# A woven convolution, quantiser and two norms: norms by matrix products in place of turned rows, a shorter quantiser, new orders

**Profiler page.** The page is one execution under the profiler, slowest core; times in us unless marked ns, Lnnn a source line. Parts: engine busy times, 40 slices in busy tenths (PEclk is TensorE's granted clock), DMA queues, the critical chain, the costliest instruction groups (busy, mean ns, idle before and its releaser), DMA issues. The chain is left out here.

```text
span 1790.1 us, 32267 instructions
## 1 busy us (share of the span) xinstructions
PE 1419.9 (79%) x10068; PEld 1300.8 (73%) x10068; DVE 982.7 (55%) x2751; ACT 792.4 (44%) x2112; POOL 527.9 (29%) x707
## 2 busy tenths in 40 slices
PE   3899989999947999547999988986565767369991
PEld 2899989999937999524899977986344634368880
DVE  7554557886435345346555663432565676554562
ACT  4211134444338777345444454753453443454440
POOL 2300037765143555410000012333100000446645
PEclk7899999999978999869999999898678969689995
DMA  7100001111103534100000001232022010024442
GB/s 233 37 1 1 3 13 28 27 27 51 81 32 114 169 107 110 53 15 1 1 0 1 1 12 32 68 93 60 12 58 57 1 71 0 31 77 125 128 117 73
DMA packets 102526, 95.00 MB, mean 53 GB/s; under 512 B 12616, under 2 KB 94164, under 8 KB 100960
## 3 DMA queue, kind: packets, MB, share of 16 engines
q1 hardware_dynamic: 90080, 64.27, 11.8%
q0 software_dynamic: 12288, 28.73, 5.9%
HBM read 46.42 MB, written 36.70 MB: 46 GB/s over the span
## 5 line engine op out<-in xcount | busy, mean ns | idle before, releaser
L1281 POOL DMA_INDIRECT slots<-U,m_slot_at x180 | 175.6, 976 | 437.4 <-DVE m_slot_at L1196 272.5
L1022 PE MATMUL m_pre<-m_xg,m_own 128*128 128x128 f32 x1888 | 257.4, 281 | 20.5 <-ACT m_h L1112 7.7
L1022 PEld LDWEIGHTS m_pre<-m_xg,m_own 128*128 128x128 f32 x1888 | 236.4, 197 | 25.0 <-issue 23.8
L1112 ACT ACTIVATE m_h<-m_pre,m_own 128x128 f32<-128x128 f32 x572 | 163.9, 377 | 59.0 <-PE m_pre L1022 51.1
L1538 PE MATMUL at_mixed<-at_v,at_probs 128*128 128x130 f32 x1296 | 178.2, 276 | 3.1 <-DVE at_normed L1636 2.3
L1538 PEld LDWEIGHTS at_mixed<-at_v,at_probs 128*128 128x128 f32 x1296 | 173.4, 192 | 7.6 <-ACT at_probs L1600 3.6
L1600 ACT ACTIVATE at_probs<-at_scores 128x384 f32<-128x384 f32 x216 | 104.9, 490 | 146.6 <-PE at_scores L1554 144.1
L1613 DVE TENSOR_REDUCE at_peaks<-at_sampled 128x1 f32<-128x512 f32 (+1 forms) x180 | 112.9, 636 | 59.3 <-PE at_sampled L1521 58.8
L1290 POOL DMA_INDIRECT U<-results,m_slot_at x108 | 103.5, 958 | 131.2 <-DMA results<-m_y 67.3
L1034 PE MATMUL m_out<-out_a,m_h 128*128 x744 | 100.2, 279 | 0.2 <-issue 0.2
L1049 PE MATMUL m_turned<-params_sb,U 128*128 128x128 f32 x108 | 23.4, 338 | 90.7 <-DVE U L1266 61.2
(11 more groups left out here) (384 smaller groups left out, 3484.2 us busy)
## 6 DMA issues: line engine op xcount, KB each, us to landing
m_x_in<-slots SPq DMA_DIRECT2D x62, 256.0 KB
results<-m_y SPq DMA_DIRECT2D x62, 256.0 KB
slots<-zeros SPq DMA_DIRECT2D x3, 2048.0 KB, 15.7
l_queries<-l_parts SPq DMA_DIRECT2D x256, 18.0 KB, 1.8
slots<-U,m_slot_at POOLq DMA_INDIRECT x180
dc_down_high<-dc_f_high POOLq DMA_DIRECT2D x8, 312.0 KB, 5.4
dc_down_low<-dc_f_low POOLq DMA_DIRECT2D x8, 312.0 KB, 9.2
X<-in_x SPq DMA_DIRECT2D x4, 576.0 KB, 5.3
```

The costliest lines, as they stand in the source:

```text
L1022: last = pe.matmul(pre[n % 2][:, c * 128:(c + 1) * 128], own[n % RING][:, c * 128:(c + 1) * 128], xg[n % RING][:, :], start=True, stop=True)
L1112: last = act.activation(h[n % HELD][:, c * 128:(c + 1) * 128], pre[n % 2][:, c * 128:(c + 1) * 128], act_func, bias=own[n % RING][:, HID + ...
L1281: pool.indirect_dma_start(slots[b], bass.IndirectOffsetOnAxis(ap=slot_at[b][k][:, n:n + 1], axis=0), tokens[b][:, n, :], None).then_inc(la ...
```

**Starting point.**

| what | us |
|---|---|
| median of 3 runs | 1795.23 |
| lowest, highest | 1794.48, 1795.85 |
| the profiled execution's own time | 1791.83 |
| its span | 1790.1 |
| PE busy | 1419.9 (79%) |
| DVE busy | 982.7 (55%) |
| ACT busy | 792.4 (44%) |
| POOL busy | 527.9 (29%) |

**Task.**

```
x = x + _L2_conv_ref(_ln_c(x), ...)      # here: from f on
t = _to_tokens(x)
t = t + _L2_ffn_ref(_ln_t(t), ...)
x = _from_tokens(t, x)
x = x + _L3_conv_ref(_ln_c(x), ...)      # here: only _ln_c(x)

# L2 conv: f = relu(conv_w x + conv_b); y1 = 5x5 and y2 = 3x3 (dilated 2) depthwise
#          filters made from the image means; out = fuse_w [y1; y2] + fuse_b
# L2 ffn
weight_bin = jnp.sign(weight - jnp.mean(weight))
effective_weight = (weight + (weight_bin - weight)) * jnp.mean(jnp.abs(weight))
y = jnp.dot(x, effective_weight) + bias
q = jnp.round(jnp.clip(y, -1.0, 1.0) * 7.0) / 7.0
return y + (q - y)
# both norms: (v - mean over the 128 channels) / sqrt(var + eps)
```

**Patch.** Both norms no longer turn the tile. TensorE multiplies it by a centring matrix (the identity less 1/128), ScalarE squares and copies the result, TensorE sums the squares over the channels with a matrix of ones, ScalarE takes the square root of the mean with eps, VectorE takes the reciprocal and multiplies. The quantiser has four VectorE operations in place of six, all in place. The shifted copies of f (`down_high`, `down_low`) hold both images, so the transfers for the second image no longer wait for the first image's convolution. The first image's features use four PSUM banks in place of two, the clears of the padding are waited for at a later point, and every planned time comes from one table.

```diff
+PLAN = {
+    "prepare": (0.0, 1.25, 2.02, 2.79, 5.9, 6.67, 20.59, 23.87, 27.87, 32.85, 36.3, 38.55),
...
+    "conv_first": (21.77, 24.52, 33.5, 39.2, 43.6, 48.0, 53.85, 62.55, 69.8, 77.05, 84.3, 90.65),
+    "conv_second": (29.45, 31.25, 36.95, 42.0, 46.4, 50.8, 60.95, 68.2, 75.45, 82.7, 92.75, 97.9),
...
+    "rec": ((48.93, 51.66, 57.46, 60.63, 66.16, 73.41, 80.66, 87.91, 92.57, 99.82, 105.59, 109.34), (69.44, 76.69, 83.94, 91.19, 98.44, 103.59, 107.34, 110.72, 112.47, 114.84, 116.84, 119.96)),
+    "mul": ((50.0, 52.19, 57.99, 61.7, 66.69, 73.94, 81.19, 88.44, 93.64, 101.51, 106.41, 110.16), (70.88, 77.51, 84.76, 92.01, 99.26, 104.41, 108.16, 111.54, 113.91, 115.66, 117.37, 120.49)),
...
-        down_high, down_low = (s.sb(n, [128, H, PF], F32R) for n in ("down_high", "down_low"))
+        down_high, down_low = (s.sb(n, [128, B * H, PF], F32R) for n in ("down_high", "down_low"))
...
-            return product if t < TB and t % 2 else pre
+            return (pre, product, norms[0].centred, norms[0].spread)[t % 4] if t < TB else pre
...
-            def turns(m):
-                for t in range(NT):
-                    yield turn_at[m][t]
+            def centre(m):
+                for t in range(NT):
+                    yield at["cent"][m][t]
...
+                    pe.matmul(rows48(norms[m].centred[:, 0:T]), centring[:, :], tile(X, t), start=True, stop=True).then_inc(centred_rows[m], 1)
+
+            def spreads(m):
+                for t in range(NT):
+                    yield at["var"][m][t]
+                    pe.wait_ge(squares_ready[m], t + 1)
                     if t >= 1:
-                        pe.wait_ge(stored[m], t)
-                    for j in range(CH):
-                        last = pe.transpose(norms[m].back[:, j * 128:(j + 1) * 128], norms[m].normed[t % 2][:, j, :], P("identity"))
-                    last.then_inc(turned_back[m], 1)
...
+                        pe.wait_ge(root_ready_of[m], t)
+                    pe.matmul(norms[m].spread[:, 0:T], P("ones"), norms[m].squared[t % 2][:, :], start=True, stop=True).then_inc(spread_ready[m], 1)
...
+                    act.activation(norms[m].squared[t % 2][:, :], norms[m].centred[:, 0:T], ACT.Square).then_inc(squares_ready[m], 1)
...
+                    act.activation(norms[m].apart[t % 2][:, :], norms[m].centred[:, 0:T], ACT.Copy).then_inc(apart_ready[m], 1)
...
+                    act.activation(norms[m].inverse[t % 2][:, :], norms[m].spread[:, 0:T], ACT.Sqrt, bias=eps[:, m:m + 1], scale=1.0 / C).then_inc(root_ready_of[m], 1)
...
             def quantise():
                 for t in range(NT):
-                    u, done = t % 2, t // 2 * 5
-                    for k in range(6):
...
-                            dve.tensor_scalar(level[u][:, :, :], level[u][:, :, :], ROUND, 1.0 / 7.0, ALU.subtract, ALU.mult).then_inc(rounding[u], 1)
-                        elif k == 3:
-                            dve.tensor_tensor(level[u][:, :, :], level[u][:, :, :], y[u][:, :, :], ALU.subtract).then_inc(rounding[u], 1)
-                        elif k == 4:
-                            dve.tensor_tensor(level[u][:, :, :], level[u][:, :, :], y[u][:, :, :], ALU.add).then_inc(rounding[u], 1)
-                        else:
-                            dve.tensor_tensor(tile(X, t), tile(X, t), level[u][:, :, :], ALU.add).then_inc(ffn_added, 1)
...
+                    dve.tensor_scalar(y[u][:, :, :], y[u][:, :, :], ROUND, None, ALU.subtract).then_inc(rounding[u], 1)
+                    yield at["q3"][t]
+                    dve.wait_ge(rounding[u], done + 3)
+                    dve.scalar_tensor_tensor(tile(X, t), y[u][:, :, :], 1.0 / 7.0, tile(X, t), ALU.mult, ALU.add).then_inc(ffn_added, 1)
+
+            def inverses(m):
+                for t in range(NT):
+                    yield at["rec"][m][t]
+                    dve.wait_ge(root_ready_of[m], t + 1)
+                    dve.reciprocal(norms[m].inverse[t % 2][:, :], norms[m].inverse[t % 2][:, :]).then_inc(inverted[m], 1)
+
+            def products(m):
+                for t in range(NT):
+                    yield at["mul"][m][t]
+                    dve.wait_ge(inverted[m], t + 1)
+                    dve.wait_ge(apart_ready[m], t + 1)
+                    dve.tensor_tensor(out_tile(m, t), rows48(norms[m].apart[t % 2][:, :]), rows48(norms[m].inverse[t % 2][:, :]), ALU.mult).then_inc(normed[m], 1)
...
-                        if b > 0 and n == 0:
-                            pool.wait_ge(conv_ready, TB)
                         for j in range(4):
-                            pool.dma_start(target[j * CM:(j + 1) * CM, :, :], source[0:CM, b * PF + j:b * PF + j + H, :]).then_inc(moved, 16)
+                            pool.dma_start(target[j * CM:(j + 1) * CM, b * H:(b + 1) * H, :], source[0:CM, b * PF + j:b * PF + j + H, :]).then_inc(moved, 16)
```

More of the change, by code:

```diff
@@ L1684, in __init__ @@
         self.XP, self.diagonal, self.gain, self.shift = XP, diagonal, gain, shift
+PLAN = {
+    "prepare": (0.0, 1.25, 2.02, 2.79, 5.9, 6.67, 20.59, 23.87, 27.87, 32.85, 36.3, 38.55),
+    "take_act": (0.77, 2.59, 4.41, 6.45, 8.27, 10.09, 21.36, 24.64, 31.27, 33.62, 37.07, 39.32),
+    "take_dve": (5.2, 5.9, 6.6, 7.3, 8.0, 8.7, 21.69, 26.55, 28.64, 34.31, 37.07, 39.37),
+    "conv_first": (21.77, 24.52, 33.5, 39.2, 43.6, 48.0, 53.85, 62.55, 69.8, 77.05, 84.3, 90.65),
+    "conv_second": (29.45, 31.25, 36.95, 42.0, 46.4, 50.8, 60.95, 68.2, 75.45, 82.7, 92.75, 97.9),
+    "conv_added": (31.25, 35.55, 38.75, 46.21, 49.38, 52.75, 63.1, 70.26, 78.07, 85.32, 94.55, 100.89),
+    "product": (53.1, 57.35, 60.2, 66.75, 74.0, 81.25, 88.5, 95.75, 100.9, 103.75, 107.55, 111.37),
[5 rows of a table added]
+    "cent": ((35.6, 45.7, 52.4, 56.65, 59.5, 66.05, 73.3, 80.55, 87.8, 95.05, 100.2, 104.5), (58.1, 65.35, 72.6, 79.85, 87.1, 94.35, 99.5, 103.05, 106.85, 109.97, 113.64, 116.94)),
+    "sq": ((36.45, 46.55, 53.25, 57.5, 60.4, 67.36, 74.61, 81.86, 89.11, 96.36, 101.51, 105.49), (59.24, 66.2, 73.45, 80.7, 87.95, 95.2, 100.35, 104.33, 107.73, 110.82, 114.49, 117.79)),
+    "cp": ((38.23, 47.21, 53.91, 58.16, 62.06, 69.1, 76.35, 83.6, 90.85, 98.1, 103.25, 108.31), (60.98, 66.86, 74.11, 81.36, 88.61, 95.86, 101.01, 106.07, 109.39, 112.22, 115.15, 118.45)),
+    "var": ((41.3, 50.1, 55.95, 58.8, 64.65, 71.9, 79.15, 86.4, 89.95, 97.2, 102.35, 106.15), (67.5, 74.75, 82.0, 89.25, 96.5, 101.65, 105.2, 108.3, 110.67, 112.18, 115.15, 118.45)),
+    "root": ((43.15, 50.95, 56.8, 59.82, 65.5, 72.75, 80.0, 87.25, 91.35, 98.6, 103.75, 107.15), (68.52, 75.77, 83.02, 90.27, 97.52, 102.67, 106.57, 109.89, 111.52, 113.3, 116.0, 119.3)),
+    "rec": ((48.93, 51.66, 57.46, 60.63, 66.16, 73.41, 80.66, 87.91, 92.57, 99.82, 105.59, 109.34), (69.44, 76.69, 83.94, 91.19, 98.44, 103.59, 107.34, 110.72, 112.47, 114.84, 116.84, 119.96)),
+    "mul": ((50.0, 52.19, 57.99, 61.7, 66.69, 73.94, 81.19, 88.44, 93.64, 101.51, 106.41, 110.16), (70.88, 77.51, 84.76, 92.01, 99.26, 104.41, 108.16, 111.54, 113.91, 115.66, 117.37, 120.49)),
+    "round": (11.91, 40.69),
+    "flow": (14.45, 43.23),
+    "sec": (14.45, 43.73),
+    "fil": (17.43, 46.83),
+    "fr": (19.61, 49.01),
+    "fl": (20.59, 50.56),
+    "gmm": 5.28,
+    "g": 6.15,
+    "kern": 9.4,
+    "w1": 22.93,
+    "w2": 26.62,
+    "w3": 27.79,
+    "w4": 28.37,
+    "w5": 31.87,
+    "bn": 23.95,
+    "bnr": 32.43,
+    "bn2": 32.81,
+}
@@ L1687 @@
 class Norm:
     def __init__(self, **parts):
-        self.rows, self.stats, self.normed, self.turned, self.back, self.scale, self.shift, self.small = (
-            parts[n] for n in ("rows", "stats", "normed", "turned", "back", "scale", "shift", "small"))
+        self.centred, self.spread, self.apart, self.squared, self.inverse = (parts[n] for n in ("centred", "spread", "apart", "squared", "inverse"))
 def convolved_tail(nc, P, XN, X, padded):
@@ L1706, in convolved_tail @@
     CM = 32
-    GROUPS = ((0, 1, 2), (3, 4, 5), (6, 7, 8), (9, 10), (11,))
-    RING = 6
-    PITCH = 7.5
     EPS = (1e-5, 1e-6)
[L1711 to L1731, removed]
+    at = PLAN
     with Stage(nc, "dc") as s:
@@ L1748, in convolved_tail @@
         y = [s.sb(f"y{u}", [128, TR, W]) for u in range(2)]
-        level = [s.sb(f"level{u}", [128, TR, W]) for u in range(2)]
+        centring, eps = s.sb("centring", [128, C]), s.sb("eps", [128, 2])
         conv = [s.ps(f"conv{u}") for u in range(2)]
         pre, product = s.ps("pre"), s.ps("product")
[L1752 to L1756, removed]
+        norms = [Norm(centred=s.ps(f"centred{m}"), spread=s.ps(f"spread{m}"), apart=[s.sb(f"apart{m}{u}", [128, T]) for u in range(2)],
+                      squared=[s.sb(f"squared{m}{u}", [128, T]) for u in range(2)], inverse=[s.sb(f"inverse{m}{u}", [128, T]) for u in range(2)]) for m in range(2)]
+        bias_ps, g_ps, totals_ps = norms[1].spread, conv[0], norms[0].centred
         zeroed, step, mean_ready, g_pre, g_ready, bias_pre, pre_ready, act_taken, dve_taken, kernels_ready = map(
```

(148 more changed lines are left out.)

44 lines of the change are left out of this document (15 added, 29 removed), and 5 rows, old and new, of the table PLAN.

**Forecast.** The prediction took VectorE's work to bound the changed stage from the first normalised tile: about 49 us before it, 94 of work, 9 for stalls and end, about 152 for 172; 1795 - 19 = 1776, likeliest 1777, range 1766 to 1790.

**After the run.** The kernel now needs 1.3% less time.

| | before | after |
|---|---|---|
| median, us | 1795.03 (1793.28 to 1797.38, 6 runs) | 1771.46 (1767.12 to 1773.38, 6 runs) |
| ratio, 95% interval | | 0.9865 (0.9852 to 0.9878) |
| profiled execution, its own time, us | 1791.83 | 1771.95 |
| its span, us | 1790.1 | 1770.2 |
| the stage, first matmul to the next stage's first, us | 172.6 | 147.1 |

The ratio is a gain of 24 us. The two profiled spans differ by 19.9 us only, because in this profile the stage starts at 1295.2 us in place of 1290.2; other profiles of this study start it anywhere from 1291.4 to 1296.5. So the stage is compared by its own length, which fell by 25.5 us.

A forecast was written before the change was run, and what follows sets the result against it.

The forecast's parts named there:

- hand-overs between short operations: In the 172 us stage before, no single engine was the bound: VectorE busy 108.9, TensorE 106.7, ScalarE 82.3, the rest hand-overs.
- VectorE's work would rise, from 109 to 133 us: In the stage, VectorE would lose 50.2 us of old operations and get 74.7 us of new products and reciprocals.
- a reciprocal costs by its columns: On VectorE, 24 reciprocals of 128x384 at 2553 ns each, 61 us; one of 36 columns takes 378 ns.
- from the first normalised tile on the time would be VectorE's: Planned slots before products were about half a microsecond, too short for the reciprocals, so VectorE's work would set the time.
- 49 us would pass until the first reciprocal and 94 us of work lie behind it: In the stage, about 49 us to the first reciprocal, then some 94 us of VectorE work, 24 x 2.55 of it reciprocals.
- no wait for the first image's shifted copies would be left: At the stage's start, the new order would need no wait for the first image's taps; part of the 49 us.
- the 9 us added for stalls, the last tile's chain and the end: In the stage, 9 us on top of the 49 and 94 us, for stalls, the last tile's chain and the end.
- VectorE's queue would have few stalls: On VectorE after the change, few stalls, since each input is planned several operations ahead.
- The other side: VectorE blocked before operations awaiting other reciprocals: 2 us of stall per tile, 24 us in all, 1800 us; slower had 0.08.
- the convolution would start 2 to 3 us earlier: At the stage's start, the new order would start the convolution 2 to 3 us earlier; part of the 49 us.

**Why the prediction held, and where it was off.**

The change makes the kernel 24 us faster (ratio 0.9865, interval 0.9852 to 0.9878; 1795.03 to 1771.46 us). The main cause is the new order, which keeps VectorE in work: with all new operations but the old order the kernel took 1793.03 us (0.998), so about 21 of the 24 us are the order's once the operations are the new ones. Whether a new order would have won as much with the old operations no run shows. The mean granted TensorE clock, 0.76 before and 0.87 after, is not the cause: with the new operations in the old order it was 0.86. What each variant's stage is made of, from the stretches of its profile (idle is length less busy):

| kernel | stage, us | VectorE busy | VectorE idle |
|---|---|---|---|
| before | 172.6 | 108.9 | 63.7 |
| before, quantiser of four operations | 164.9 | 96.3 | 68.6 |
| new operations, old order | 171.6 | 131.1 | 40.5 |
| the same, second norm's reciprocal and product moved | 163.1 | 134.4 | 28.7 |
| after | 147.1 | 130.3 | 16.9 |
| after, quantiser of six operations | 161.2 | 143.6 | 17.6 |
| after, reciprocals replaced by multiplications | 119.1 | 81.0 | 38.1 |

Point by point:

- That hand-overs between short operations and no one engine bounded the stage before: right as far as the trace shows it. VectorE was idle 63.7 of 172.6 us, 35.5 of it waiting for turned rows copied by ScalarE. With the quantiser of four operations put into the kernel before, VectorE had 12.6 us less work and the stage was 7.7 us shorter, so its work was paid in part, though it was idle over a third of the time.
- That VectorE's work would rise, from 109 to 133 us: right, it rose to 130.3, some 3 us less than forecast. The 24 reciprocals cost 61.1 us, the 24 products 13.2; their durations were read from operations of the same shape in the trace before and came out within 0.01 us.
- That a reciprocal costs by its columns: right, 2546 ns for 384. The Trainium skill's page "VectorE: DVE Perf Modes", under "First, the fixed hardware budget", says that the reciprocal runs as an iterated hardware divide with a repeat count of 8. The traces agree that it is no ordinary elementwise operation: the multiplication put in its place took 357 ns. If the eight repeats were eight cycles a column, the slope would be larger than it is: (2553 - 378) / (384 - 36) = 6.25 ns a column, which is six cycles at the 0.96 GHz that the page gives under "Specifications".
- That from the first normalised tile on the time would be VectorE's: right. It was busy 92.0 of the 94.2 us from there on; with the old six-operation quantiser put back VectorE had 13.4 us more work and the stage was 14.1 us longer; with the reciprocals replaced by multiplications (the norms then divide by nothing) the kernel fell to 1742.13 us and TensorE, busy 62.7 of 65 us, took over.
- That 49 us would pass until the first reciprocal and 94 us of work lie behind it: measured 51.9 us, and 92.0 us of work in 94.2. Part of the reason given for the 49 us, that no wait for the first image's shifted copies would be left, brought nothing: TensorE waited 0.49 us for them before and 0.62 us after.
- The step that was off is the 9 us added for stalls, the last tile's chain and the end. These came to 2.2 us of idle time behind the first reciprocal and 1.0 us to the next stage. So the stage was forecast at 152 us and took 147.1, and the kernel at 1777 us for 1771.46. The forecast's own sum, 152 us for 172, gives 20 us and 1775; it took off 19 and went on to 1777 without a reason.
- That VectorE's queue would have few stalls because every input is planned several operations ahead: right, and it is the point on which the gain hangs. In the old order the quantiser's first operation stands right behind the product that feeds it through TensorE and ScalarE, and VectorE waits 1.68 us per regular tile. With the second norm's reciprocal and product moved into that wait the kernel took 1783.79 us (0.9933) in place of 1793.03.
- The other side, 2 us of stall per tile and a time of 1800 us, didn't come with this order; with the old one it nearly did, at 1.68 us per regular tile and 1793 us, though there VectorE waited for TensorE and ScalarE and not for other reciprocals.
- That the convolution would start 2 to 3 us earlier: right, 23.1 us into the stage in place of 25.4. The places for both images' shifted copies can't be credited with a measured part: with one place, filled anew for the second image, the ratio was 0.9869 (0.9844 to 0.9895) beside 0.9865.

The parts don't add up singly, because they bear on one another. The shorter quantiser alone in the kernel before brought 10 us (0.9943), all new operations in the old order 3.6 us: so the new norms in the old order seem to cost some 6 us by themselves, perhaps as their 61 us of reciprocals eat the idle time that the shorter chain frees. This is not shown: the difference rests on two intervals of 0.15 and 0.23% on either side and no run of the norms alone. Between the variant with the two operations moved and the kernel after lie another 16.0 us of the stage. The traces put them down to 11.9 us less idle time, mostly among the first image's tiles and at the end, and 4.1 us less busy time; these parts were not tried one by one.

**What to carry to other kernels.**

Write a stage's length as busy plus idle time of the engine with the most work, before and after: a change may add 21 us of work to it and still win 25 us, if it takes 47 us of its idle time away. In a hand-ordered queue look for an operation that stands right behind the one whose result it needs by way of other engines, and put an independent long operation between them; moving two operations of every tile gave 8 us here (ratio 0.998 to 0.9933) without changing what is computed.

Price each new operation from a row of its own kind and width. A sum over channels by a matrix of ones puts the same value on all 128 partitions, so the reciprocal runs over 384 columns (2546 ns) where turned rows needed 3 to 9 (175 to 215 ns, in the groups of the kernel before). With multiplications of the same shape in place of the wide reciprocals the stage was 28 us shorter; a narrow reciprocal in the new norms was not tried.

**What the runs showed of the hardware that was not expected.**

In the regular tiles an operation of VectorE that doesn't need the one ahead of it started before that one's recorded end, and one that needs it, and so waits for its semaphore, started after. Behind a reciprocal of 2.54 us the next operation started 2.58 us from its start if it was its own product (1366.21 to 1368.79), and 2.46 us if it was independent (1369.93 to 1372.39); behind an operation of 0.36 us it was 0.38 to 0.40 and 0.28 us. It adds up. With the new operations in the old order and the second norm's reciprocal and product moved, VectorE has the same operations as in the kernel after and is busy 134.4 us in place of 130.3; there 23 of the 24 reciprocals have their own product right behind them, in the kernel after 8.

The Trainium skill's page "VectorE: DVE Perf Modes", under "The DRAIN you can't avoid", says that the next operation does not start until the pipe is empty, but that one which is not held back starts earlier. It also says that eight copies took the same time with a semaphore after each as with one after the last. The timeline shows the earlier start, and no run here repeats the eight copies. What these runs add is that an operation that waits for the one just ahead starts about 0.12 us later than an independent one in its place.
